# A four-graph attention block on eight cores: new order on all engines, head weights turned over on chip, low parts entering a product last, elu from Wh + 1

### What does this kernel compute?

```python
h = maximum(layernorm(x), 0)
x = x + deg * (h @ Wi.T + b) + adj @ (h @ Wj.T)              # layer 0
h = maximum(layernorm(x), 0)
# layer 1: four attention heads, then one over their outputs, then a small MLP
def gat_heads(x, adj, W, a):
    Wh = einsum('bnf,hfo->bhno', x, W)
    e = leaky(Wh @ a[:, :O] (rows) + Wh @ a[:, O:] (columns), 0.01)
    return softmax(where(adj > 0, e, -1e9)) @ Wh
g = elu(gat_heads(h, adj, W_heads, a_heads))                 # 4 heads x 256, laid side by side
o = elu(gat_heads(g, adj, W_out, a_out))
y = relu(o @ w1 + b1) @ w2 + b2 + o
x = x + layernorm(y) * gamma + beta
```

### Which lines change?

The transposed adjacency and the transposed head weights are no longer loaded: TensorE transposes both into PSUM (`turn_adjacency`, `turn_w`), and the columns W a are made directly (`head_columns`). wij and the head weights get one semaphore for each part of their load, and the splits of wij, wv and wo are made in two halves. A product does the two passes that need no late low part first, and waits for that low part only ahead of its last third. Wh is kept with 1 added, so that a head's output is PV + 1 (the rows of the normalised attention sum to 1), and elu + 1 = max(min(exp(x), 1), x + 1) is one operation behind the exponential; the 1 is taken off where the high and low parts are made. The fused clip of heads 0 to 3 (on VectorE or ScalarE) is gone. `hidden_high_psum` makes the high part straight from PSUM for some units. The order of all lists and the bank tables are new, the order of the heads now differs from graph to graph, and the warm-up matmuls go from 36 to 29.

```diff
-            sp.dma_start(adj_ti[:, :]..., adj_t.rearrange("(t p) m -> p t m", p=P)).then_inc(adj_t_in, 16)
-            sp.dma_start(wv_t[:, :, :], w_heads_t.rearrange("h (t p) f -> p (h t) f", p=P)).then_inc(heads_t_in, 16)
...
-            def product(dst, terms):
-                passes = [(l[i], r[j]) for l, r in terms for i, j in ((0, 0), (0, 1), (1, 0))]
...
+            def products(outs, late, ready, n):
+                first, second = [(0, 0), (0, 1) if late == "lhs" else (1, 0)], [(1, 0) if late == "lhs" else (0, 1)]
+                for step, orders in enumerate((first, second)):
+                    if step == 1:
+                        pe.wait_ge(ready, n)
+                    for k, (dst, fresh, terms) in enumerate(outs):
+                        passes = [(l[q], r[w]) for q, w in orders for l, r in terms]
...
+            def turn_w(h):
+                pe.wait_ge(constants, CONST_IDENT)
+                pe.wait_ge(heads_in[h], 16)
+                for f in range(DT):
+                    for o in range(DT):
+                        c = NF + h * D + o * P
+                        last = nc.tensor.transpose(tiles(BANK_WT[h])[:, o, f * P:(f + 1) * P], wv[:, f, c:c + P], ident[:, :])
+                last.then_inc(wt_psum, 1)
+            def head_columns(h):
+                pe.wait_ge(a_heads_in, 16)
+                pe.wait_ge(wt_kept, h + 1)
+                for f in range(DT):
+                    for o in range(DT):
+                        last = nc.tensor.matmul(head_column[:, h * DT + f, :], wv_t[:, h * DT + o, f * P:(f + 1) * P], a_h[:, h, o, :],
+                                                start=(o == 0), stop=(o == DT - 1))
+                last.then_inc(columns_psum, 1)
...
-            def wv_low():
-                low(wv_s[1][:, :, :], wv, wv_s[0][:, :, :], wv_hi, 1, wv_lo)
+            def wv_low(f):
+                low(wv_s[1][:, f, :], wv[:, f, :], wv_s[0][:, f, :], wv_hi, f + 1, wv_lo)
...
+            def elu_max(h, b):
+                dve.wait_ge(wo_lo, WO_CHUNKS)
+                dve.wait_ge(ht_lo[h], b)
+                dve.wait_ge(ex_ready[h], b + 1)
+                nc.vector.scalar_tensor_tensor(out=hh[h], in0=p[h], scalar=1.0, in1=tiles(BANK_PV[h][b]),
+                                               op0=ALU.min, op1=ALU.max).then_inc(hh_ready[h], 1)
...
+            def ht_high_kept(h, b):
+                act.wait_ge(l2_psum, b)
+                act.wait_ge(hh_ready[h], b + 1)
+                nc.scalar.activation(ht_s[0][:, DT * h:DT * h + DT, :], hh[h], ACT.Copy, bias=-1.0)
+                nc.scalar.activation(hh[h], hh[h], ACT.Copy, bias=-1.0).then_inc(ht_hi[h], 1)
...
-            warm_up(12, 0)
+            warm_up(23, 1)
             turn_h1(0)
-            warm_up(7, 1)
+            warm_up(4, 2)
+            turn_adjacency()
             first_products(0)
-            head_rows()
+            turn_w(0)
+            pe.wait_ge(ad_lo, 1)
+            turn_w(1)
+            turn_w(2)
+            neighbour_sums(0)
```

More of the change, by code:

```diff
@@ L338, in _ @@
             rstd_1(3)
-            x_plus_bias(2)
             rstd_2(0)
-            wv_low()
+            wv_low(1)
+            rstd_2(1)
             x1_plus_beta(0)
+            wo_low(0)
             x_plus_bias(3)
+            normalise(0, 0)
+            normalise(2, 0)
+            x1_plus_beta(1)
+            rstd_2(2)
+            normalise(3, 0)
+            wo_low(1)
+            pt_low(2, 0)
+            normalise(0, 1)
+            ht_low(2, 0)
+            normalise(2, 1)
+            rstd_2(3)
             w1_low()
+            normalise(1, 1)
+            x1_plus_beta(2)
+            pt_low(1, 1)
             w2_low()
[L346 to L363, removed]
-            x1_plus_beta(3)
[L365 to L387, removed]
+            normalise(0, 2)
+            out_plus_b2(0)
+            pt_low(3, 2)
+            normalise(1, 3)
+            normalise(3, 3)
+            pt_low(1, 3)
+            normalise(2, 3)
+            pt_low(3, 3)
+            rstd_3(0)
+            out_plus_b2(1)
+            pt_low(2, 3)
+            hidden_low(1)
+            ht_low(1, 3)
+            ht_low(0, 3)
+            x1_plus_beta(3)
+            rstd_3(1)
             out_plus_b2(2)
-            rstd_3(1)
-            hidden_low(2)
             out_plus_b2(3)
@@ L399, in _ @@
         def _(pe):
-            def product(dst, terms):
-                passes = [(l[i], r[j]) for l, r in terms for i, j in ((0, 0), (0, 1), (1, 0))]
-                for n, (lhs, rhs) in enumerate(passes):
-                    last = nc.tensor.matmul(dst, lhs, rhs, start=(n == 0), stop=(n == len(passes) - 1))
+            def products(outs, late, ready, n):
[5 more added lines that the diff above has]
+                        passes = [(l[q], r[w]) for q, w in orders for l, r in terms]
+                        for m, (lhs, rhs) in enumerate(passes):
+                            closing = k == len(outs) - 1 or outs[k + 1][1]
+                            last = nc.tensor.matmul(dst, lhs, rhs, start=(fresh and step == 0 and m == 0),
+                                                    stop=(closing and step == 1 and m == len(passes) - 1))
                 return last
@@ L420, in warm_up, with turn_adjacency @@
                     nc.tensor.matmul(bank[:, k, :], zeros[:, 0:P], zeros[:, :], start=True, stop=True)
-            def head_rows():
-                pe.wait_ge(heads_t_in, 2 * 16)
-                for h in range(H):
-                    for o in range(DT):
[L427 to L436, removed]
+            def turn_adjacency():
+                pe.wait_ge(constants, CONST_IDENT)
+                pe.wait_ge(degrees, NT)
+                turn_over(tiles(BANK_AD), adj_f).then_inc(ad_psum, 1)
@@ L438, in turn_h1 @@
             def turn_h1(b):
                 pe.wait_ge(constants, CONST_IDENT)
-                pe.wait_ge(h_full, b + 1)
+                pe.wait_ge(h_full, NT * (b + 1))
                 turn_over(tiles(BANK_H1T[b]), h_f).then_inc(h1t_psum, 1)
             def first_products(b):
[L445 to L450, removed]
@@ L451, in first_products @@
-                last.then_inc(m_psum, 1)
-            def neighbour_sums(b):
[L455 to L461, removed]
+                pe.wait_ge(wij_hi, DT)
@@ new lines, in first_products @@
+                pe.wait_ge(wij_lo, DT)
+                pe.wait_ge(h1t_hi, b + 1)
+                outs = [(bank[:, BANK_M[b] + i, :], True,
+                         [(parts(h1t_s, slice(None), f, slice(i * P, (i + 1) * P)),
+                           tuple(q[:, f].rearrange("p s o -> p (s o)") for q in wij_s)) for f in range(DT)]) for i in range(NT)]
+                products(outs, "lhs", h1t_lo, b + 1).then_inc(m_psum, 1)
+            def neighbour_sums(b):
+                pe.wait_ge(ad_lo, 1)
+                pe.wait_ge(mj_hi, b + 1)
+                outs = [(tiles(BANK_X1[b])[:, i, :], i == 0,
+                         [(parts(ad_s, slice(None), j, slice(i * P, (i + 1) * P)),
+                           parts(mj_s, slice(None), j, slice(None))) for j in range(NT)]) for i in range(NT)]
+                products(outs, "rhs", mj_lo, b + 1).then_inc(x1_psum, 1)
@@ L463, in turn_h2 @@
             def turn_h2(b):
                 pe.wait_ge(constants, CONST_IDENT)
-                pe.wait_ge(h2_ready, b + 1)
+                pe.wait_ge(h2_ready, NT * (b + 1))
                 turn_over(tiles(BANK_H2T[b]), h2).then_inc(h2t_psum, 1)
             def features(c, b):
[L470 to L473, removed]
-                                   [(parts(h2t_s, slice(None), f, slice(i * P, (i + 1) * P)),
-                                     parts(wv_s, slice(None), f, slice(c * CW, (c + 1) * CW))) for f in range(DT)])
@@ L476, in features @@
-                last.then_inc(wh_psum[c], 1)
+                pe.wait_ge(wv_lo, DT)
+                pe.wait_ge(h2t_hi, b + 1)
+                outs = [(bank[:, BANK_WH[c][b] + i, 0:CW], True,
+                         [(parts(h2t_s, slice(None), f, slice(i * P, (i + 1) * P)),
+                           parts(wv_s, slice(None), f, slice(c * CW, (c + 1) * CW))) for f in range(DT)]) for i in range(NT)]
+                products(outs, "lhs", h2t_lo, b + 1).then_inc(wh_psum[c], 1)
             def rows_of(k, b):
@@ L505, in head_out @@
                                   parts(pt_s[h], slice(None), j, slice(None))) for j in range(NT)]
[L506 to L507 removed]
+                    outs.append((tiles(BANK_PV[h][u])[:, i, :], i == ts[0], terms))
+                products(outs, "lhs" if h == LAST else "rhs", pt_lo[h], u + 1).then_inc(pv_psum[h], 1)
             def layer2(h, b):
[L511 to L519 removed]
+                first, final = h == HEAD_ORDER[b][0], h == HEAD_ORDER[b][-1]
+                pe.wait_ge(wo_lo, WO_CHUNKS)
+                pe.wait_ge(ht_hi[h], b + 1)
+                for step, orders in enumerate((((0, 0), (0, 1)), ((1, 0),))):
+                    if step == 1:
```

(268 more changed lines are left out.)

808 lines of the change are left out of this document (335 added, 473 removed).

### What did one profiled run look like?

One profiled execution on the slowest core, in us unless ns is written; L12 is line 12 of the kernel. 1 busy time (PEld: TensorE's weight loads), 2 busy tenths in 40 slices (PEclk: granted clock), 3 DMA queues, 4 the chain that ended last, 5 costly groups with the idle time before them and its releaser, 6 DMA issues. The chain is left out here.

```text
span 175.7 us, 3245 instructions; the slowest of 8 cores (174.4 to 175.7 us)
## 1 busy us (share of the span) xinstructions
PE 149.2 (85%) x1008; PEld 130.6 (74%) x1008; DVE 139.5 (79%) x376; ACT 113.4 (65%) x265; POOL 79.6 (45%) x72
## 2 busy tenths in 40 slices
PE   7739849488929998999999998999999999996960
PEld 2316447286928987998999997998899999894940
DVE  1372679999999588767998678899949769998794
ACT  3231435533538879899989999999568693464420
POOL 1100648657562273853754556239304705224431
PEclk9987996969996999999999999999999999999996
DMA  4898998200000000000000000000000000100111
GB/s 89 240 259 202 285 304 89 33 0 0 0 0 2 4 0 2 0 4 0 2 2 4 0 0 2 4 0 2 4 0 0 0 0 4 45 16 0 63 60 60
DMA packets 7744, 7.81 MB, mean 44 GB/s; under 512 B 816, under 2 KB 7472, under 8 KB 7728
## 3 DMA queue, kind: packets, MB, share of 16 engines
q1 hardware_dynamic: 7728, 7.61, 17.3%
HBM read 6.56 MB, written 1.05 MB: 43 GB/s over the span
## 5 line engine op out<-in xcount | busy, mean ns | idle before, releaser
L255 POOL TENSOR_TENSOR ht_lo<-hh_all,ht_hi 128x512 fp32r<-128x512 f32 x13 | 17.2, 1325 | 16.0 <-ACT ht_hi L858 9.2
L818 ACT ACTIVATE p_all<-z_all,negm 128x256 f32<-128x256 f32 x40 | 20.0, 507 | 0.0
L516 PE MATMUL bank<-wo_hi,ht_hi 128*128 128x258 f32 x64 | 18.7, 292 | 0.0
L404 PE MATMUL bank<-pt_hi,wh_hi 128*128 128x256 f32 x64 | 18.6, 290 | 0.1
L313 POOL TENSOR_TENSOR p_all<-p_all,rinv 128x512 f32<-128x512 f32 x11 | 11.5, 1048 | 15.4 <-DVE rinv L1230 15.4
L807 ACT ACTIVATE z_all<-z_all,f 128x256 f32<-128x256 f32 x40 | 18.1, 511 | 0.5 <-DVE m L1204 0.5
L516 PE MATMUL bank<-wo_lo,ht_hi 128*128 128x258 f32 x64 | 18.1, 283 | 0.0
L516 PE MATMUL bank<-wo_hi,ht_lo 128*128 128x258 f32 x64 | 18.1, 283 | 0.0
L404 PE MATMUL bank<-pt_hi,wh_lo 128*128 128x256 f32 x64 | 18.0, 281 | 0.0
L404 PE MATMUL bank<-pt_lo,wh_hi 128*128 128x256 f32 x64 | 18.0, 281 | 0.0
L404 PE MATMUL bank<-wv_hi,h2t_hi 128*128 128x344 f32 x48 | 15.7, 327 | 0.8 <-DVE h2t_lo L1127 0.8
(11 more groups left out here) (136 smaller groups left out, 497.9 us busy)
## 6 DMA issues: line engine op xcount, KB each, us to landing
x_all<-in_x_dram SPq DMA_DIRECT2D x4, 256.0 KB, 7.9
p_all<-in_W_heads_t_dram SPq DMA_DIRECT2D x1, 1024.0 KB, 10.5
z_all<-in_L_gnn_W_heads_dram SPq DMA_DIRECT2D x4, 256.0 KB, 9.8
hh_all<-in_L_gnn_W_out_dram SPq DMA_DIRECT2D x1, 1024.0 KB, 8.3
out_dram<-x_all SPq DMA_DIRECT2D x3, 256.0 KB, 2.2
wij<-in_L_gnn_W_t_dram SPq DMA_DIRECT2D x1, 512.0 KB, 6.1
y_yg<-in_L_gnn_w_dram SPq DMA_DIRECT2D x2, 256.0 KB, 6.6
p_all<-in_adj_dram SPq DMA_DIRECT2D x1, 256.0 KB, 7.0
```

Source lines behind the costliest of these rows:

```text
L255: nc.gpsimd.tensor_tensor(dst, full, hi.bitcast(F32), ALU.subtract).then_inc(lo_done, 1)
L404: last = nc.tensor.matmul(dst, lhs, rhs, start=(n == 0), stop=(n == len(passes) - 1))
L516: last = nc.tensor.matmul(bank[:, BANK_L2[b] + i, 0:W2N], ht_s[q][:, k, i * P:(i + 1) * P], wo_s[r][:, k, :], start=(h == HEAD_ORDER[0] an ...
L818: last = nc.scalar.activation(p[h][:, i, :], z[h][:, i, :], ACT.Exp, bias=m, accum_out=rsum[h][:, b, i, :])
```

### How long did it take before?

| | before |
|---|---|
| time, median of 3 | 177.57 us (177.43 to 178.3) |
| profiled execution: time, span of the slowest core | 177.56 us, 175.7 us |
| granted TensorE clock, mean of the cores | 0.945 to 0.962 |
| PE busy, 1008 matmuls | 149.2 us (85%) |
| VectorE busy | 139.5 us (79%) |
| ScalarE busy | 113.4 us (65%) |
| GpSimd busy | 79.6 us (45%) |
| PE busy in the first 60 us | 44.2 us, of which 24 warm-up matmuls in the first 45 us take 7.7 |
| all 36 warm-up matmuls | 11.0 us |
| moved by DMA | 7.81 MB; W_heads_t 1024 KB and adj_t 256 KB of it |
| first matmul of features | at 43.2 us |

### What was expected?

The prediction took TensorE to set the pace from about 60 to 150 us, with slack in the first 60 us behind VectorE; 177.6 - 6 (start) - 1 (end) = 170.6 us, range 166.5 to 175.

### Did it help?

New time over old: 0.891, so faster.

The kernel after takes 158.69 us (median of 4 runs, 158.11 to 158.88) against 177.94 us for the one before on the same chip: a ratio of 0.891, 95% interval 0.887 to 0.895. That is 19.2 us less, where 7 were forecast, and outside the range.

A forecast was written before the change was run, and what follows sets the result against it.

The forecast's parts named there:

- TensorE is full from 60 to 150 us: Middle of the kernel: TensorE, busy 19.45 of 20 us, sets the pace, so elu time saved there buys almost nothing.
- Late low part: First 60 us: products no longer wait for their late low part, about 0.7 us each, perhaps four times, 2 us saved.
- the end: Last units' MLP: one ScalarE copy fewer (0.4 us) and low parts awaited later save about 1 us.
- Loads: First 60 us: 1.28 MB less at 316 GB/s brings head weights, W_out and VectorE's column sums 4 us earlier.
- VectorE's long instruction beside GpSimd: First 60 us: a 4.79 us column sum beside a 4.61 us GpSimd subtraction; halving that subtraction saves some 2 us.
- Start: First 60 us: shorter by about 6 us in all, passed on to the end because TensorE is full behind them.
- TensorE's added work: First 60 us: 20 transposes and 16 narrow matmuls for 24 matmuls less, some 4 us more, half in idle time: minus 2.
- The way to the other side: VectorE low parts beside GpSimd work and mid-kernel TensorE waits, ten stalls of 1 us: 179 us; chance of slower 0.09.

### Why was the prediction wrong?

The direction was right, the size was not: 7 us forecast, 19.2 measured. Two mechanisms were right, the smaller load in its size too, the waits for low parts in their kind but priced far too low. That the cheaper elu buys almost nothing was wrong.

**Main cause of the outcome.** TensorE stopped waiting for low parts. With each product of the kernel after made to wait for its low part in front again, it took 167.53 us instead of 158.69: 8.8 of the 19.2 us. The elu with one operation less is worth 4.7 to 5.1 (with the old elu put back, 163.81), and the 1.28 MB not loaded 3.9 (with the loads put back, 162.56). With all three undone at once the kernel took 179.00 us against 177.96 before. So the three parts together are the whole gain, and the new lists are worth nothing without them; but the first needs the lists: put into the old lists in 50 of 67 places, the late low part gave 0.6 us, within the noise. Why exactly the old lists can't use it is argued from the waits (they end on other operations, on low parts 2 to 5 us late, or on a low part that the list itself awaits ahead of transposes), not shown by undoing an order.

**Step that failed first: "TensorE is full from 60 to 150 us, so VectorE and ScalarE time saved by the elu buys almost nothing".** It rested on 19.45 us busy of 20. A matmul of 256 columns lasts 0.28 us in the trace while the next starts 0.12 us later, so gaps up to 0.16 us behind it don't show in busy time. By distances between starts, TensorE lost 6.9 us from 60 to 140 us before, of which idle time shows 2.7, and 2.6 after. Matmuls started from 60 to 140 us went from 594 to 626. The weight loads' column had it: 18.50 us of 20 before, 19.88 after. The Trainium skill, "Perfetto Trace Analysis", section "Identifying the Most-Contended Engine", calls matmul busy time a poor measure of headroom and points to the share of the weight loads; this trace agrees, by those two numbers. With the old elu back, this stretch loses 6.4 us again. The step cost 4.7 to 5.1 us of forecast.

**Late low part, "0.7 us each, perhaps four times, 2 us": measured 8.8.** This is the largest miss, some 6 us. The size of one was about right, the count was wrong. With the wait put back in front, 13 waits for low parts add up to 11.2 us, in layer 0, in the attention heads, in the second layer and in the MLP, 6.8 of them behind layer 0; I had counted four in the start, and 1 us for the end.

**Loads, "1.28 MB at 316 GB/s, 4 us earlier": measured 3.9.** Right in size. The path was another than the head weights I named: a bias of 128 KB stood in the queue behind the 1 MB, an operation in VectorE's list waited for it, and the low part of the first product stood behind that operation (5.0 us of TensorE's wait in one piece with the loads put back).

**VectorE's long instruction beside GpSimd, "some 2 us should go": too small, as far as the runs tell.** The column sum of 4.79 us that I cited was one of five long instructions, 11.7 us beyond their usual durations; "the others last 0.41" was a misreading, as three more of the sixteen column sums lasted about 1.49 us. With GpSimd's long subtractions cut short in the kernel before, it took 169.87 us instead of 178.30 on the same chip, 8.4 us less. In the kernel after, VectorE instructions exceed the shortest of their form by 9.1 us in all, against 26.6 before. This can't be added to the three parts: with those undone the excess was still only 8.2 us, and the kernel was no faster than the old.

**Start, "about 6 us": 15.1.** Until TensorE had done 37.0 us of matmul work (each matmul counted by the usual distance to the next start) it took 70.1 us before and 55.0 after on the slowest core (69.4 and 53.1 by the median of the eight). Of these 15.1, undoing the three parts took back 9.6; 5.5 stay with lists and splits. The rest of the kernel gave 3.5 us where I had 1; there the three parts give 10.0, and the new lists alone cost 6.5.

**TensorE's added work, "some 4 us more", counted as minus 2: measured 1.8.** The transposes and narrow products are partly offset by what fell away: usual distances add up to 126.8 us against 125.0. Warm-up took 6.6 us less of TensorE's time, 3.6 to 0.8 us of it at the end, but with the three parts undone a shorter warm-up brought nothing to be seen.

**The way to the other side** (low parts moved to VectorE collide with GpSimd, and the time ends at 179 us) did not come: VectorE's excess fell to a third, as GpSimd's work fell from 79.6 to 58.6 us.

### What carries over to other kernels?

Read how full TensorE is from the starts of its matmuls or from its weight loads, not from busy time: at 97% busy, it still lost 9% of a stretch here, and one operation less between two products was worth half its duration. Where operands are split in parts, let a product begin with the parts that are there; but have other products' order and banks follow, as nearly the same edit in the old order gave 0.6 us. Parts of a change that fit each other can't be priced one by one from the trace of before: sum the waits of a kind over all stages, and put a small load that an in-order engine needs early ahead of the large ones.

### What did the runs show of the hardware?

In these traces a VectorE instruction with two inputs in SBUF does not end before a large GpSimd tensor_tensor that was running when it started: 4.79 us beside 4.61, and a 0.15 us instruction on 128x2 values took 4.28 us (ending at 51.28, GpSimd's at 51.27), then 2.25 us where that GpSimd instruction was half as large. The one GpSimd tensor_tensor seen to hold nobody is the 128x2 `rs` of the layer norms: a two-input column sum beside it, at 28.34 us before, took 0.41 us. Some instructions with one input in SBUF are held too: a rounding copy of 128x512 values from SBUF (`ht_hi`) took 1.27 us instead of 0.40 at 120.97 us before, beside a subtraction on GpSimd. Between two GpSimd instructions in a row the waiting one gets through (42.50 us, where the first ended at 42.49 and the second ran on to 44.83), so cutting the large one in two bounds the wait. An instruction that reads PSUM and one SBUF tensor kept its 0.67 us. The Trainium skill, "SBUF — State Buffer", section "Who interferes with whom", states it as a lock: a VectorE instruction with two SBUF inputs contends with a GpSimd instruction that reads SBUF, and the later one is blocked whole. These traces agree in the cases above with two inputs, but for `rs`, which reads SBUF and blocked nothing.

The granted TensorE clock averaged 0.952 on the core shown before and 0.973 after; (1 - 0.952) x 175.7 = 8.4 us and (1 - 0.973) x 156.5 = 4.2 us at full clock are missing. Fewer waits in the start also left fewer slow stretches; no run separates the two.
